# Cross-attention with a recurrent scan on 8 cores: order of the last logits, the program row product, tile 0's turning and the scan input's shift

## The chip, the cores and the metric

The kernel runs on all 8 cores of one Trainium2 chip. The batch of 32 sequences is split evenly, four sequences to a core, and no core talks to another. The metric is the device time in microseconds of the slowest core. A core has a matrix engine (TensorE, PE in the profile, with its weight loads as PEld), a vector engine (VectorE, DVE), a scalar engine with function tables (ScalarE, ACT), GpSimd (POOL) and SyncE (SP), which issues most transfers. Each runs its own list of instructions, and they wait for each other by semaphores.

## What is computed

The reference, cut to what matters, for T = 256, H = 256, 8 heads of 32 and S = 64 states:

```python
x = layernorm(builder_state, g1, beta1)
base_n = layernorm(base_state, g1, beta1)
x = builder_state + mha(x, base_n, W_qkv, b_qkv, W_o, b_o)      # softmax attention, 8 heads
residual = x
xn = layernorm(x, g2, beta2)
U = (xn @ W_in.T + b_in) @ Bmat
def step(s, u_t):
    s = silu(s @ A.T) + u_t
    return (s, s)
_, states = scan(step, zeros, U over t)
x = residual + einsum('tbs,sh->bth', states, Cmat)
mod = program_probs.mean(axis=1) @ W_prog.T + b_prog
return x + mod[:, None, :]
```

## The kernel before, in words

The program has two stages. In the first, for each of the core's four sequences, the inputs are normalised, turned and projected to queries, keys and values, and the attention scores are made twice: once with queries as rows, from which DVE takes a maximum for each row (L524), and once as **logits** with keys as rows (`logits`, L792), to which a second product adds the negated maxima (L796). ACT then takes the exponential of a whole logits unit, 128 x 1024 (L416). In the second stage a scan of 255 steps runs: PE multiplies the last state by A (L1141), ACT applies Silu (L485), and the matrix products of the input at t + 1 are already laid out beside the state, so that one product gives the next argument. Between two steps PE does a fixed small piece of the other work (values, output projection, second layer norm turned, scan input, output), plus a product whose result nobody reads (L931), all by a table over the 32 steps of a tile. Time is cut in 8 tiles of 32 steps for four sequences, so a tile has 128 rows.

PSUM is laid out by hand: three units of four slots each (`unit`, used in turn by scores and logits, pair after pair of heads) and two banks of two slots (`bank`). Logits of one sequence and one group of four heads take two units: heads 0 and 1 in the first, heads 2 and 3 in the second. Each head contracts over 32 rows, so the four heads stand in four different row groups of the array. `take_units` lets PE wait until both units have been read by their former readers.

The change lies where the first stage ends. Every engine's order is written out by hand. PE's order there is: turn tile 0's attention output (L883), turn the maxima of sequence 3's first group (L783), project tile 0 (L892), `logits(3, 0)`, turn the second group's maxima (`maxima(3, 1)`, L783), `logits(3, 1)`, then `setup_last`: the scan input's shift `late_bu` in a slot of unit 2 (L819, L821, eight passes of one column) and the **row product** `late_mod`, the mean of the program probabilities times W_prog, in another slot of unit 2 (L822). After it `first_norm_transposed` turns tile 0's normalised rows into `turn_bank`, which is slot 0 of bank 1 (L899), then come the attention values of three heads of tile 1 (L862), the scan input of tile 0 (`scan_input`, L906), the values of the other five heads, and the scan.

`logits(3, 1)` writes unit 0, last read by DVE's maxima of sequence 3, and unit 1, last read by ACT's exponential of `logits(3, 0)`, first half. Its second product needs the negated maxima as columns, which DVE copies (L531). `setup_last` waits until ACT has read unit 2.

DVE's order there: the residual of tile 0 (L636), its statistics (L638 to L643), the copy of the turned maxima (L531), the normalised rows (L647, after POOL's power L360), the copy of the shift (`setup_shift`, L589), the copy of the turned rows (L654), the scan input with the shift added (L657), and the copy of the row product plus b_prog into `mod` (`setup_rows`, L593). ACT's order: the four exponentials of sequence 3 (L416), one table load for Silu (listed at L485), and the 255 Silus.

The waits that matter in `setup_last` are these:

```python
pe.wait_ge(setup_done, 1)
pe.wait_ge(exp_done, 4 * (B - 1) + 2)
```

Of the kernel before, what the change touches and what calls it, by code (L numbers as in the profile page):

```python
# [16 lines left out]
def xattn_seq_kernel(nc, x, ctx_in, probs, wkvT, wqT, vectors, pack, rows, wprog, out):  # L17
# [8 lines left out]
    B, T, H = x.shape  # L26
# [4 lines left out]
    NG = H // P  # L31
# [11 lines left out]
    with stack:  # L43
# [86 lines left out]
        y_bank = [bank[1][:, 1, :]] + [unit[2][:, 2, :]] * (NK - 1)  # L130
        z_bank = unit[0][0:S, 0, 0:B]
        out_bank = [unit[1][:, 2 * i, :] for i in range(2)]
        late_mod = unit[2][:, 3, :]
        late_bu = unit[2][S:P, 2, 0:1]
        clock_bank = unit[2][P - HD:P, 0:2].rearrange("p a b -> p (a b)")

# [97 lines left out]
        def unit_number(what, s, g, u):  # L234
            return 2 * pairs.index((what, s, g)) + u
# [252 lines left out]
        def _(dve):  # L488
# [96 lines left out]
                    .then_inc(setup_done, 1)  # L585

            def setup_shift():
                dve.wait_ge(setup_psum, 2)
                dve.tensor_copy(bu[S:P, :], late_bu).then_inc(setup_done, 1)  # L589

            def setup_rows():
                dve.wait_ge(rows_in, 16)
                dve.tensor_tensor(mod[:], late_mod, row_in[:, 1], ALU.add).then_inc(setup_done, 1)  # L593

# [54 lines left out]
            def make_input(k):  # L649

                if k == 0:
                    setup_shift()
                dve.wait_ge(x2T_psum, NJ * (k + 1))
                dve.tensor_copy(xn2T[:], turn_bank).then_inc(x2T_done, 1)  # L654

                dve.wait_ge(u_psum, 2 * (k + 1))
                shifted = dve.tensor_scalar(yu[S:P, k].rearrange("p b t -> p (b t)"), u_bank, bu[S:P, :], None, ALU.add)  # L657
                if k == NK - 1:
                    shifted = dve.tensor_scalar(late_yu[S:P], u_bank.rearrange("p (b t) -> p b t", b=B)[:, :, TE:TO],
                                                bu[S:P, :], None, ALU.add)  # L660
                shifted.then_inc(u_done, 1)
# [7 lines left out]

            make_rows(0)  # L670
            make_input(0)
            setup_rows()
            divide(1)
            for k in range(1, NK):
                if k > 1:
# [17 lines left out]
        def _(pe):  # L693
# [5 lines left out]
            def take_bank(what, n):  # L699
# [2 lines left out]
                    pe.wait_ge(*single_read(*bank_before(what, n)))  # L702
                return bank_of(what, n)

            def take_units(what, s, g):

                for u in range(2):
                    i = unit_number(what, s, g, u)
                    if i >= NS:
                        before, s1, g1_ = pairs[(i - NS) // 2]  # L710
                        pe.wait_ge(max_done if before == "scores" else exp_done, 4 * s1 + 2 * g1_ + (i - NS) % 2 + 1)

            def transposes(src, b, halves, normed, by_block):
                for c in range(NC):
# [64 lines left out]
            def maxima(s, g):  # L779
                pe.wait_ge(max_done, 4 * s + 2 * g + 2)  # L780
                dst = take_bank("turned", 2 * s + g)
                for c in range(NC):
                    last = pe.transpose(dst[:, 0, P * c:P * c + P], neg_max[:, g, c], ident[:])  # L783
                last.then_inc(turned_psum, 1)

            def logits(s, g):
                pe.wait_ge(turned_done, 2 * s + g + 1)
                pe.wait_ge(ones_done, 1)
                take_units("logits", s, g)
                for c in range(NC):  # L790
                    for j in range(NJ):
                        pe.matmul(unit_of("logits", s, g, j // 2)[:, 2 * (j % 2) + c],  # L792
                                  kT[s][head_rows(j), g, P * c:P * c + P], qT[s][head_rows(j), g],
                                  start=True, stop=False, tile_position=(HD * j, 0))
                    for j in range(NJ):
                        prod = pe.matmul(unit_of("logits", s, g, j // 2)[:, 2 * (j % 2) + c],  # L796
                                         ones_r[head_rows(j)], neg_maxT[s % 2][head_rows(j), g],
                                         start=False, stop=True, tile_position=(HD * j, 0))
                        if c == NC - 1:
                            prod.then_inc(logit_psum[j // 2], 1)  # L800
# [10 lines left out]
                pe.wait_ge(sel_zero, 1 + B)  # L811
                pe.matmul(dst[0:PR, 1, 0:B], prob_part[:], sel_batch[:], start=True, stop=True).then_inc(setup_psum, 1)

            def setup_last():

                pe.wait_ge(setup_done, 1)
                pe.wait_ge(exp_done, 4 * (B - 1) + 2)
                for k in range(NG):
                    pe.matmul(late_bu, wu_raw[:, k], beta2[:, k:k + 1], start=(k == 0), stop=False)  # L819
                for m in range(NG):  # L820
                    pe.matmul(late_bu, bmat[:, m], b_in[:, m:m + 1], start=False, stop=(m == NG - 1))  # L821
                pe.matmul(late_mod, prob_meanT[:].rearrange("p b t -> p (b t)"), wprogT[:], start=True, stop=True)\  # L822
                    .then_inc(setup_psum, 1)

            def first_scores():

# [69 lines left out]
            def first_norm_transposed():  # L896
                pe.wait_ge(norm2_done, 1)
                for g in range(NG):
                    last = pe.transpose(turn_bank[:, g], xn2[:, P * g:P * g + P], ident[:])  # L899
                last.then_inc(x2T_psum, NJ)  # L900
# [135 lines left out]
                first_project(part)  # L1036
            logits(3, 0)
            maxima(3, 1)
            logits(3, 1)
            setup_last()  # L1040
            first_norm_transposed()
            two_batches(1, 0, range(0, 3))
            scan_input(0, 0)
            scan_input(0, 1)
# [161 lines left out]
```

## Time and profile before

| | us |
|---|---|
| median of 3 runs | 204.12 |
| lowest and highest of them | 203.9 and 204.18 |
| the profiled execution, whole | 204.0 |
| its span on the slowest core | 201.8 |
| spans of the 8 cores | 200.9 to 201.8 |
| first Silu of the scan, on the slowest core | 70.55 |
| last Silu of the scan, on the same core | 198.1 |

The whole time of the profiled execution is 2.2 us more than the span of its slowest core. Times in the views are microseconds from the start of a core's span. In the timeline a row gives the start, the time from the first start to the last end of a group, the engine, the line of the kernel, the operation and what it writes and reads; brackets tell how long the engine had sat idle and what it had waited for. A product of full 32-bit floats shows as two records, one for each pass; "x8" behind four products is therefore no surprise. A record of PE includes the way through the array, so that records overlap.

### The profile page before, as it was taken

To read this page: it belongs to the slowest core of one execution; us is meant where nothing else is said; L and a number is where in the kernel's file an instruction comes from. 1 tells how busy PE (TensorE), PEld (TensorE's weight loads), DVE (VectorE), ACT (ScalarE), POOL (GpSimd) and SP (SyncE) were. 2 spreads that over 40 slices of the span, in tenths; PEclk is the share of its full clock that TensorE was granted. 3 is DMA by queue.
4 is the path that set the end of the run, shared out by engine and by line. 5 is a ranking of instruction groups with operands and counts; after the bars stand their busy time and mean duration, and the time that the engine had idled before them with its cause. 6 is when DMAs were issued, how large, how long until landed. Compare 5 with 4: busy or idle time off the path is not lost.

```text
span 201.8 us, 8236 instructions; the slowest of 8 cores (200.9 to 201.8 us)
## 1 busy us (share of the span) xinstructions
PE 193.2 (96%) x3748; PEld 121.3 (60%) x3748; DVE 68.5 (34%) x191; ACT 80.0 (40%) x318; POOL 32.8 (16%) x43
## 2 busy tenths in 40 slices
PE   6788999999997999999999999999999999999994
PEld 7667777776775756665665556556546547333241
DVE  4664963545369313223123123123113112310000
ACT  2145376657634833333333333333333333333331
POOL 2226489800001010102002002001100200200000
PEclk9999999999999999999999999999999999999999
DMA  4999500000000000000000001001000000000000
GB/s 121 278 267 238 149 0 3 2 0 3 3 3 0 3 3 3 3 4 28 3 12 21 3 5 29 3 3 31 3 3 29 3 3 29 3 0 22 12 0 26
DMA packets 5762, 6.85 MB, mean 34 GB/s; under 512 B 544, under 2 KB 5216, under 8 KB 5728
## 3 DMA queue, kind: packets, MB, share of 16 engines
q1 hardware_dynamic: 5440, 6.19, 11.6%
q8 instruction: 29, 0.48, 1.0%
q10 hardware_dynamic: 288, 0.14, 0.3%
q14 instruction: 5, 0.04, 0.1%
HBM read 5.28 MB, written 1.05 MB: 31 GB/s over the span
## 4 chain that ended last, share of the span: by engine, by line
PE 91%; DMA 2%; ACT 2%; DVE 2%; issue 1%; SPq 0%; DVEq 0%; ACTq 0%
PE unit L931 34%; PE unit L1141 12%; PE bank L862 6%; PE unit L773 4%; PE unit L792 4%; PE bank L938 4%; PE unit L962 4%; PE bank L759 4%; PE bank L738 4%; PE bank L750 4%; DMA x_in<-in_x 2%; PE unit L973 2%; PE bank L906 2%; PE bank L717 1%; PE unit L796 1%
## 5 line engine op out<-in xcount | busy, mean ns | idle before, releaser
L931 PE MATMUL unit<-packed 128*32 128x192 f32 (+3 forms) x508 | 110.8, 311 | 0.0
L485 ACT ACTIVATE yu<-unit 64x4 f32<-64x4 f32 x247 | 42.1, 170 | 81.9 <-PE unit L1141 81.9
L1141 PEld LDWEIGHTS unit<-yu,packed 128*32 128x32 f32 x992 | 35.8, 108 | 55.8 <-ACT yu L485 47.7
L1141 PE MATMUL unit<-yu,packed 128*32 128x4 f32 x992 | 57.5, 183 | 0.1
L931 PEld LDWEIGHTS unit<-packed 128*32 128x32 f32 x508 | 42.6, 110 | 0.0
L862 PE MATMUL bank<-v_aug,probs_exp 128*32 128x33 f32 x896 | 31.6, 202 | 0.0
L360 POOL TENSOR_TENSOR rstd<-rstd,minus_half 128x1 f32<-128x1 f32 x8 | 4.4, 552 | 115.9 <-DVE rstd L643 115.9
L524 DVE TENSOR_REDUCE neg_max<-unit 128x4 f32<-128x1024 f32 x16 | 18.9, 1220 | 4.2 <-PE unit L773 4.1
L862 PEld LDWEIGHTS bank<-v_aug,probs_exp 128*32 128x32 f32 x896 | 19.8, 110 | 0.2 <-issue 0.2
L416 ACT ACTIVATE probs_exp<-unit 128x1024 f32<-128x1024 f32 x16 | 15.8, 1022 | 6.0 <-PE unit L796 6.0
L962 PE MATMUL unit<-packed,oT 128*32 128x128 f32 x224 | 12.3, 281 | 0.0
L792 PE MATMUL unit<-qT,kT 32*128 32x256 f32 x128 | 10.1, 400 | 0.9 <-ACT probs_exp L416 0.9
L773 PE MATMUL unit<-kT,qT 32*128 32x256 f32 x128 | 9.2, 399 | 0.9 <-ACT qT L403 0.6
L654 DVE COPY xn2T<-bank 128x256 f32<-128x256 f32 x8 | 3.4, 424 | 18.3 <-PE bank L938 18.1
L759 PE MATMUL bank<-wkv,cnT 128*128 128x256 f32 x32 | 7.8, 387 | 0.6 <-ACT kT L396 0.6
L325 POOL TENSOR_TENSOR rstd<-rstd,minus_half 128x2 f32<-128x2 f32 x8 | 5.7, 714 | 15.5 <-DVE rstd L511 15.4
L750 PE MATMUL bank<-xnT,wq 128*128 128x256 f32 x32 | 7.7, 385 | 0.4 <-ACT v_aug L410 0.4
L738 PE MATMUL bank<-cnT,wkv 128*128 128x256 f32 x32 | 7.8, 388 | 0.1
L636 DVE TENSOR_TENSOR resid<-unit,resid 128x256 f32<-128x256 f32 x7 | 3.0, 425 | 14.6 <-PE unit L962 14.6
L668 DVE TENSOR_TENSOR out_sb<-unit,resid 128x256 f32<-128x256 f32 x7 | 3.0, 424 | 14.6 <-PE unit L973 14.6
L569 DVE RECIPROCAL rinv<-bank 128x8 f32<-128x8 f32 x7 | 1.5, 207 | 19.0 <-PE bank L862 19.0
L796 PE MATMUL unit<-neg_maxT,ones_r 32*128 32x256 f32 x64 | 7.8, 463 | 0.0
(125 smaller groups left out, 209.8 us busy)
## 6 DMA issues: line engine op xcount, KB each, us to landing
x_in<-in_x SPq DMA_DIRECT2D x4, 256.0 KB, 7.3
resid<-in_x SPq DMA_DIRECT2D x4, 256.0 KB, 10.0
out<-out_sb SPq DMA_DIRECT2D x7, 128.0 KB
c_in<-in_ctx SPq DMA_DIRECT2D x3, 256.0 KB, 7.2
packed<-in_pack SPq DMA_DIRECT2D x1, 736.0 KB, 11.3
wkv<-in_wkvT SPq DMA_DIRECT2D x2, 256.0 KB, 6.2
wq<-in_wqT SPq DMA_DIRECT2D x1, 256.0 KB, 6.5
prob_in<-in_ctxb_2048x SPq DMA_DIRECT2D x1, 256.0 KB, 9.1
```

The source lines that it names most:

```text
L416: act.activation(probs_exp[s][:, NJ * g + 2 * u:NJ * g + 2 * u + 2].rearrange("p j c t -> p (j c) t"), unit_of("logits", s, g, u)[:], ACT. ...
L485: act.activation(state(t)[0:S], z_bank, ACT.Silu).then_inc(y_ready, 1)
L524: dve.tensor_reduce(neg_max[:, g, :, 2 * HD * u:2 * HD * u + 2 * HD:HD].rearrange("p c j -> p j c"), unit_of("scores", s, g, u)[:].rearran ...
L738: last = pe.matmul(dst[:, g], wkv[:, k, P * g:P * g + P], cnT[b % 2][:, k], start=(k == 0), stop=(k == NG - 1))
L750: last = pe.matmul(dst[:, g], wq[:, k, P * g:P * g + P], xnT[b % 2][:, k], start=(k == 0), stop=(k == NG - 1))
L759: last = pe.matmul(dst[:, c], cnT[b % 2][:, k, P * c:P * c + P], wkv[:, k, H:2 * H], start=(k == 0), stop=(k == NG - 1))
L773: prod = pe.matmul(unit_of("scores", s, g, j // 2)[:, 2 * (j % 2) + c], qT[s][head_rows(j), g, P * c:P * c + P], kT[s][head_rows(j), g], s ...
L792: pe.matmul(unit_of("logits", s, g, j // 2)[:, 2 * (j % 2) + c], kT[s][head_rows(j), g, P * c:P * c + P], qT[s][head_rows(j), g], start=Tr ...
L862: prod = pe.matmul(values_v[TO * b:TO * b + TO, h], probs_exp[b][:, h, c, TO * k:TO * k + TO], v_aug[:, b, c, h], start=(c == 0), stop=(c ...
L931: pe.matmul(clock_bank[:, 0:columns], aT2[:, 0:HD], woT[:, 0, 0:columns], start=True, stop=True, tile_position=(0, P - HD))
L962: prod = pe.matmul(y_bank[k][TO * b:TO * b + TO, cols], oT[:, g, TO * b:TO * b + TO], woT[:, g, cols], start=(g == 0), stop=(g == NG - 1), ...
L1141: z = pe.matmul(z_bank[HD * i:HD * i + HD], aT2[:, HD * i:HD * i + HD], state(t - 1), start=True, stop=True, tile_position=(0, HD * i))
```

## The change

Four things are moved, and none is added or left out but waits.

`logits(3, 1)`, the last of the logits, is written two heads at a time: take unit 0, all products of heads 0 and 1, take unit 1, all products of heads 2 and 3. All other logits stay as they were. `setup_last` is split. The row product (`setup_rows`) goes in front of `logits(3, 1)` and writes slot 0 of bank 1 instead of a slot of unit 2. It waits for `x1_done`, as the other slot of that bank holds tile 0's projection, which DVE reads in L636. `first_norm_transposed` follows directly on the logits, behind a new wait for `setup_done` 2, since it writes the slot that the row product stood in. The scan input's shift (`setup_shift`) comes behind it. On DVE the row product's copy comes directly after the normalised rows, and the shift's copy behind the copy of the turned rows. POOL's wait for `setup_done` 3 is not changed, and the third of these is now the shift.

```diff
-        late_mod = unit[2][:, 3, :]
+        late_mod = bank[1][:, 0, :]
 ...
             def setup_shift():
+                dve.wait_ge(setup_psum, 3)
+                dve.tensor_copy(bu[S:P, :], late_bu).then_inc(setup_done, 1)
+
+            def setup_rows():
                 dve.wait_ge(setup_psum, 2)
-                dve.tensor_copy(bu[S:P, :], late_bu).then_inc(setup_done, 1)
-
-            def setup_rows():
                 dve.wait_ge(rows_in, 16)
                 dve.tensor_tensor(mod[:], late_mod, row_in[:, 1], ALU.add).then_inc(setup_done, 1)
 ...
                 if k == 0:
-                    setup_shift()
+                    setup_rows()
                 dve.wait_ge(x2T_psum, NJ * (k + 1))
                 dve.tensor_copy(xn2T[:], turn_bank).then_inc(x2T_done, 1)
+                if k == 0:
+                    setup_shift()
+                    dve.wait_ge(setup_done, 3)
 ...
             make_input(0)
-            setup_rows()
             divide(1)
 ...
             def logits(s, g):
                 pe.wait_ge(turned_done, 2 * s + g + 1)
                 pe.wait_ge(ones_done, 1)
-                take_units("logits", s, g)
+                if (s, g) == (B - 1, NG - 1):
+                    for u in range(2):
+                        take_unit("logits", s, g, u)
+                        logits_of(s, g, [2 * u, 2 * u + 1])
+                else:
+                    take_units("logits", s, g)
+                    logits_of(s, g, range(NJ))
 ...
-            def setup_last():
+            def setup_rows():
 
                 pe.wait_ge(setup_done, 1)
+                pe.wait_ge(x1_done, 1)
+                pe.matmul(late_mod, prob_meanT[:].rearrange("p b t -> p (b t)"), wprogT[:], start=True, stop=True)\
+                    .then_inc(setup_psum, 1)
+
+            def setup_shift():
+
                 pe.wait_ge(exp_done, 4 * (B - 1) + 2)
                 for k in range(NG):
                     pe.matmul(late_bu, wu_raw[:, k], beta2[:, k:k + 1], start=(k == 0), stop=False)
                 for m in range(NG):
-                    pe.matmul(late_bu, bmat[:, m], b_in[:, m:m + 1], start=False, stop=(m == NG - 1))
-                pe.matmul(late_mod, prob_meanT[:].rearrange("p b t -> p (b t)"), wprogT[:], start=True, stop=True)\
-                    .then_inc(setup_psum, 1)
+                    last = pe.matmul(late_bu, bmat[:, m], b_in[:, m:m + 1], start=False, stop=(m == NG - 1))
+                last.then_inc(setup_psum, 1)
 ...
             logits(3, 0)
             maxima(3, 1)
+            setup_rows()
             logits(3, 1)
-            setup_last()
+            pe.wait_ge(setup_done, 2)
             first_norm_transposed()
+            setup_shift()
             two_batches(1, 0, range(0, 3))
```

What stands in a row on PE from the turned maxima of sequence 3's second group to the scan input of tile 0, before (`neg_max` the maxima, `qT,kT` the logits' first product, `neg_maxT,ones_r` their second, `vecs` and `wu_raw` the shift, `prob_meanT` the row product, `xn` tile 0's normalised rows):

```order
L783 MATMUL bank<-ident,neg_max 128x128
L792 MATMUL unit<-qT,kT 128x256 [waits max_done,exp_done,ones_done,turned_done]
L792 MATMUL unit<-qT,kT 128x256 x3
L796 MATMUL unit<-neg_maxT,ones_r 128x256 x4
L792 MATMUL unit<-qT,kT 128x256 x4
L796 MATMUL unit<-neg_maxT,ones_r 128x256 x4
L819 MATMUL unit<-vecs,wu_raw 64x1 [waits exp_done,setup_done]
L819 MATMUL unit<-vecs,wu_raw 64x1
L821 MATMUL unit<-vecs,packed 64x1 x2
L822 MATMUL unit<-wprogT,prob_meanT 128x256
L899 MATMUL bank<-ident,xn 128x128 [waits norm2_done]
```

And now, the same stretch on PE:

```order
L832 MATMUL bank<-wprogT,prob_meanT 128x256 [waits x1_done,setup_done]
L806 MATMUL unit<-qT,kT 128x256 [waits max_done,ones_done,turned_done]
L806 MATMUL unit<-qT,kT 128x256
L810 MATMUL unit<-neg_maxT,ones_r 128x256 x2
L806 MATMUL unit<-qT,kT 128x256 x2
L810 MATMUL unit<-neg_maxT,ones_r 128x256 x2
L806 MATMUL unit<-qT,kT 128x256 [waits exp_done]
L806 MATMUL unit<-qT,kT 128x256
L810 MATMUL unit<-neg_maxT,ones_r 128x256 x2
L806 MATMUL unit<-qT,kT 128x256 x2
L810 MATMUL unit<-neg_maxT,ones_r 128x256 x2
L918 MATMUL bank<-ident,xn 128x128 [waits norm2_done,setup_done]
```

The wait for the exponential has gone from the first of the logits to the first of heads 2 and 3, the row product has come ahead of them all, and the shift (now L839 and L841) stands behind the turned rows.

On DVE, from the normalised rows of tile 0 to its scan input, before:

```order
L647 TENSOR_SCALAR xn<-resid,nmean,rstd 128x256 [waits pool_pow2]
L589 COPY bu<-unit 64x1 [waits setup_psum]
L654 COPY xn2T<-bank 128x256 [waits x2T_psum]
L657 TENSOR_SCALAR yu<-bank,bu 64x128 [waits u_psum]
L593 TENSOR_TENSOR mod<-unit,row_in 128x256 [waits rows_in]
```

And now:

```order
L648 TENSOR_SCALAR xn<-resid,nmean,rstd 128x256 [waits pool_pow2]
L594 TENSOR_TENSOR mod<-bank,row_in 128x256 [waits rows_in,setup_psum]
L655 COPY xn2T<-bank 128x256 [waits x2T_psum]
L589 COPY bu<-unit 64x1 [waits setup_psum]
L661 TENSOR_SCALAR yu<-bank,bu 64x128 [waits u_psum,setup_done]
```

The copy of the row product now stands ahead of the copy of the turned rows, and the shift's behind it, with a wait for the shift in front of the scan input.

## Rows read from the trace of the kernel before

**Rows 1.** The page: head, chain by engine, exponentials (busy us, mean ns | idle before)

```profile
span 201.8 us, 8236 instructions; the slowest of 8 cores (200.9 to 201.8 us)
...
PE 91%; DMA 2%; ACT 2%; DVE 2%; issue 1%; SPq 0%; DVEq 0%; ACTq 0%
...
L416 ACT ACTIVATE probs_exp<-unit 128x1024 f32<-128x1024 f32 x16 | 15.8, 1022 | 6.0 <-PE unit L796 6.0
```

**Rows 2.** Last tile's Silus: count, ns min/median/max, first and last start; core 2

```profile
L485 ACT ACTIVATE late_yu<-unit x8: 170/170/172, 194.5 to 198.1; 64x4 f32<-64x4 f32 x8
```

**Rows 3.** Timeline of core 2, end of the first stage: exponentials, table load, Silu

```profile
64.45 1.94 ACT L416 ACTIVATE probs_exp<-unit 128x1024 f32<-128x1024 f32 x2 [2.25 <-PE unit L796]
...
67.03 1.94 ACT L416 ACTIVATE probs_exp<-unit 128x1024 f32<-128x1024 f32 x2 [0.64 <-PE unit L796]
...
68.98 1.28 ACT L485 ACT_TABLE_LOAD   x1
...
70.55 0.17 ACT L485 ACTIVATE yu<-unit 64x4 f32<-64x4 f32 x1 [0.28 <-PE unit L1141]
```

**Rows 4.** Timeline of core 2's ACT at the program's start

```profile
1.66 1.28 ACT L373 ACT_TABLE_LOAD   x1 [1.66 <-PEq L1188]
2.96 0.20 ACT L373 ACTIVATE table_seed<-table_seed 1x1 f32<-1x1 f32 x1
```

**Rows 5.** Timeline of core 2, around both last logits

```profile
63.02 0.31 PEld L792 LDWEIGHTS unit<-qT,kT 32*128 32x128 f32 x8
...
63.56 0.32 PEld L792 LDWEIGHTS unit<-qT,kT 32*128 32x128 f32 x8
...
64.33 0.20 PEld L783 LDWEIGHTS bank<-ident,neg_max 128*128 128x128 f32 x2 [0.23 <-issue]
...
64.81 0.42 DVE L531 CAST neg_maxT<-bank 128x256 fp32r<-128x256 f32 x1
...
65.49 0.41 DVE L647 TENSOR_SCALAR xn<-resid,nmean,rstd 128x256 f32<-128x256 f32 x1 [0.26 <-POOL rstd L360]
65.59 0.34 PEld L792 LDWEIGHTS unit<-qT,kT 32*128 32x128 f32 x8 [1.06 <-DVE neg_maxT L531]
...
65.94 0.46 PE L796 MATMUL unit<-neg_maxT,ones_r 32*128 32x256 f32 x1
65.95 0.39 PE L792 MATMUL unit<-qT,kT 32*128 32x256 f32 x3
```

**Rows 6.** Timeline of core 2, from the shift to the first product of the scan

```profile
66.93 0.31 PEld L819 LDWEIGHTS unit<-vecs,wu_raw 128*64 128x64 f32 x4 [0.23 <-issue]
...
67.49 0.29 PEld L822 LDWEIGHTS unit<-wprogT,prob_meanT 64*128 64x128 f32 x2
...
68.11 0.20 PEld L899 LDWEIGHTS bank<-ident,xn 128*128 128x128 f32 x2 [0.33 <-issue]
...
68.22 0.16 DVE L589 COPY bu<-unit 64x1 f32<-64x1 f32 x1 [2.32 <-PE unit L822]
68.48 0.46 PEld L862 LDWEIGHTS bank<-v_aug,probs_exp 128*32 128x32 f32 x24 [0.17 <-issue]
...
68.59 0.42 DVE L654 COPY xn2T<-bank 128x256 f32<-128x256 f32 x1 [0.20 <-PE bank L899]
...
69.06 0.14 PEld L906 LDWEIGHTS bank<-xn2T,wu 128*32 128x32 f32 x3
...
69.77 0.36 DVE L657 TENSOR_SCALAR yu<-bank,bu 64x128 f32<-64x128 f32 x1 [0.76 <-PE bank L906]
70.16 0.42 DVE L593 TENSOR_TENSOR mod<-unit,row_in 128x256 f32<-128x256 f32 x1
...
70.28 0.20 PE L1141 MATMUL unit<-yu,packed 128*32 128x4 f32 x2
```

**Rows 7.** Timeline of core 2's PE, where scan input and values stand together

```profile
69.10 0.29 PE L862 MATMUL bank<-v_aug,probs_exp 128*32 128x33 f32 x6
69.20 0.28 PE L906 MATMUL bank<-xn2T,wu 128*32 128x128 f32 x2
```

More of the change, by code:

```diff
@@ L587, in setup_shift @@
             def setup_shift():
-                dve.wait_ge(setup_psum, 2)
+                dve.wait_ge(setup_psum, 3)
                 dve.tensor_copy(bu[S:P, :], late_bu).then_inc(setup_done, 1)
             def setup_rows():
+                dve.wait_ge(setup_psum, 2)
                 dve.wait_ge(rows_in, 16)
@@ L703, in take_bank, with take_unit @@
                 return bank_of(what, n)
+            def take_unit(what, s, g, u):
+                i = unit_number(what, s, g, u)
+                if i >= NS:
+                    before, s1, g1_ = pairs[(i - NS) // 2]
+                    pe.wait_ge(max_done if before == "scores" else exp_done, 4 * s1 + 2 * g1_ + (i - NS) % 2 + 1)
             def take_units(what, s, g):
                 for u in range(2):
[L708 to L711, printed above, removed]
+                    take_unit(what, s, g, u)
             def transposes(src, b, halves, normed, by_block):
@@ L788, in logits, with logits_of @@
                 pe.wait_ge(ones_done, 1)
-                take_units("logits", s, g)
+                if (s, g) == (B - 1, NG - 1):
[5 more added lines that the diff above has]
+                    logits_of(s, g, range(NJ))
+            def logits_of(s, g, heads):
                 for c in range(NC):
-                    for j in range(NJ):
+                    for j in heads:
                         pe.matmul(unit_of("logits", s, g, j // 2)[:, 2 * (j % 2) + c],
@@ L794, in logits @@
                                   start=True, stop=False, tile_position=(HD * j, 0))
-                    for j in range(NJ):
+                    for j in heads:
                         prod = pe.matmul(unit_of("logits", s, g, j // 2)[:, 2 * (j % 2) + c],
```

## The prediction

> **What bounds the kernel now.** I read the page's head and chain first. PE is on 91% of the chain [rows 1], but that share holds two quite different stages, so the next view is where the scan begins and ends: 255 Silus, the first at 70.55 us and the last at 198.1, on the slowest core [rows 2, 3]. That is 127.5 us, 0.50 us a step. Nothing in the change touches a step of the scan, so the question is one only: at what time does the first Silu run? Whatever it gains there, the end gains.
>
> The first Silu has two conditions, and they stand close together. One is ACT's own list: the last pair of exponentials starts at 67.03 and ends at 68.97, the table load follows at 68.98 and takes 1.28, so ACT is free at 70.26 [rows 3]. A first instruction can follow a table load by 0.02 us, as at the program's start (1.66 + 1.28 = 2.94, next at 2.96) [rows 4]. So ACT's list alone would allow 70.28. The other is the chain over PE and DVE: turned rows at 68.11, their copy at 68.59, scan input at 69.06, DVE's sum at 69.77, first product of the scan at 70.28, Silu at 70.55 [rows 6, 3]. This one ends last, by 0.27 us. To see only the longer path and to credit all of its gain would be the mistake here: ACT's list takes over after 0.27 us, and the prediction needs both.
>
> **The change on ACT's list.** The exponential at 67.03 waited for the logits [rows 3], and these started to load at 65.59 [rows 5]. Their two conditions are the maxima's copy on DVE, 64.81 + 0.42 = 65.23, and unit 1, free when the exponential that began at 64.45 has ended, 1.02 later [rows 1], at 65.47. The second came last. With two heads at a time, heads 0 and 1 need only the copy. A load follows a copy by 0.05 us (copy of the turned rows 68.59 + 0.42 = 69.01, load 69.06) [rows 6], which gives 65.28.
>
> Ahead of them now stands the row product. The maxima are turned from 64.33 [rows 5]; a turning of the same shape, of tile 0's rows, took 0.37 us from its load to the load of what followed (68.11 to 68.48) [rows 6]. So the row product loads at 64.70. It took 0.62 us from its load to the next one (67.49 to 68.11) [rows 6], and so it lets go at 65.32. It lies in a wait of PE from 64.70 to 65.28 and sticks out by 0.04. What hides it is that wait; without it 0.62 us would stand on the path. Heads 0 and 1 therefore load at 65.32 in place of 65.59, a gain of 0.27.
>
> From the load of a logits group to its exponential it took 64.45 - 63.02 = 1.43 and 67.03 - 65.59 = 1.44 us [rows 3, 5]. With half the heads it can't be longer for the pair that goes first, as each row group does the same steps as before: 0.54 us for 128 keys (63.02 to 63.56) whether two or four groups work. It might be shorter by a few 0.01 us; I take 1.44. The exponential of unit 0 then starts at 65.32 + 1.44 = 66.76. ACT is free from 64.45 + 1.94 = 66.39, so it isn't in the way. The second exponential starts 0.92 later (1.94 less 1.02) at 67.68; heads 2 and 3, loaded as before at 65.59 when unit 1 comes free, are ready at 67.03. So all of ACT's list moves up by 0.27: table load at 68.71, free at 69.99, first Silu possible at **70.01**.
>
> **The change on the chain over PE and DVE.** Heads 2 and 3 stand in other row groups than 0 and 1, so their steps run beside. Both pairs are through when the second is, as before, and what follows the logits loads at 66.93 [rows 6]. That is now the turning of tile 0's rows, which stood at 68.11: the shift (66.93 to 67.49, 0.56 us) and the row product (0.62 us) have gone from ahead of it, 1.18 in all. Its new wait is for DVE's copy of the row product. The product is through the array before 65.9, DVE's normalised rows end at 65.49 + 0.41 = 65.90 [rows 5], and the copy takes 0.42 (as at 70.16) [rows 6], so 66.32. It is 0.6 us early, and costs nothing; what is queued behind this wait on PE is everything up to the scan, which is why its slack matters.
>
> The copy of the turned rows comes 0.48 after the turning's load (68.11 to 68.59): 67.41 to 67.83, so that the scan input could load at 67.88. But PE has other things ahead of it. The shift loads at 66.93 + 0.37 = 67.30 and takes 0.56, until 67.86. The values of three heads need 0.46 for their loads [rows 6]: 68.32. So the scan input loads at 68.32 at the latest, against 69.06, a gain of 0.74. DVE's copy of the shift started 0.11 after the load of what followed on PE (68.11 to 68.22) and took 0.16 [rows 6]: 67.97 to 68.13 now, well before DVE's sum. From the scan input's load on the steps are as before: 0.71 to DVE's sum, 69.03; 0.51 to the first product, 69.54; 0.27 to the Silu, **69.81** [rows 6, 3].
>
> **The sum.** The first Silu runs at the later of 70.01 and 69.81, so at 70.01: a gain of 0.54 us. Of the chain's 0.74, 0.20 stays unused, and the table load is what ends last then. ACT waits for it with the product ready. The profiled execution's own time is 204.0, so it gives 203.46; it stands 0.12 below the median of the runs shown, and against that median the sum is 204.12 - 0.54 = 203.58, which I round to 203.6. Whatever DVE and POOL do earlier (the row product's copy has gone from 70.16, and so POOL's first sum comes about 2 us earlier) had room before and has more now.
>
> **Bounds of the steps.** Heads 0 and 1 can't load before 65.28, which would add 0.04 to the gain. If PE puts a longer pause between row product and logits, since it goes from one use of its rows to another, every 0.1 us takes as much from ACT's list, until at 65.59 nothing is left of its gain and the first Silu runs at 70.28.
>
> **A rule against the change.** The rows that bear on how two pairs share the array are these: one product of the maxima starts at 65.94, before three of the logits' passes at 65.95 that stand ahead of it in the program, in other row groups [rows 5]; and values in other column groups start at 69.10, before parts of the scan input at 69.20 that stand ahead of them [rows 7]. So groups don't wait for each other, and the forecast goes by that. The Trainium skill, page "TensorE: Matmul & The Clock Gate", section "Part 3: Packing small matmuls — row/col tiling", says that products start and end strictly in program order, and that only weight loads are pulled ahead. By that rule heads 2 and 3 would stand behind all steps of heads 0 and 1 and the change would be worth nothing. The trace does not agree, at both places.
>
> **The rivals.**
>
> *A. The pairs run one after the other.* Two pairs of 2 x 0.54 us each, on half of the array, from 65.32: PE is held until 67.48, plus the 0.23 us between the last step and the next load (64.33 - 63.02 - 1.08) [rows 5], so the turning loads at 67.71, 0.40 earlier than before. The scan input follows 0.37 + 0.56 + 0.46 = 1.39 later, at 69.10, 0.04 later than before. ACT's list moves up by 0.11 only (second exponential at 66.40 + 1.44 = 67.84 in place of 67.95), which doesn't decide. The first Silu runs at 70.59 and the time is 204.16. It is what the rule above gives. Against it are the four rows named there; for it, that no row shows pairs that begin apart. Chance 0.10.
>
> *B. ACT's list gains nothing.* The row product isn't covered, or the loads after it need a pause, and heads 0 and 1 start as late as before. The chain over PE still gains, but ACT is free at 70.26 as now: first Silu 70.28, gain 0.27, time 203.85. For it, that the cover is only 0.58 us for 0.62; against it, that both are durations of the same shape in this trace. Chance 0.13.
>
> *C. Slower: the second pair does not only wait but starts anew.* If each pair costs what a whole group costs from load to next load, 64.33 - 63.02 = 1.31 us, the turning loads at 65.32 + 2.62 = 67.94 and the scan input at 69.33, 0.27 later than before. Then the first Silu runs at 70.82 and the time is 204.4. It decides as soon as the turning loads later than 67.67, for then 1.39 more is past 69.06. Chance 0.04.
>
> *D. More than forecast.* A pair of heads comes through quicker than four heads do, by up to 0.2 us, until the other chain's 0.74 is all of the gain: 203.4. No row shows a pair alone, so this stays open. Chance 0.06.
>
> **How the numbers follow.** My forecast, the table load as the last condition with 203.6 and an own range of 203.4 to 203.8, has 0.67. From 203.3 to 204.0 the range holds it, B and D, 0.86, less some for the spread of three runs (203.9 to 204.18), so about 0.8; A and C are left out. A measurement of this kernel can tell about 0.2%, or 0.41 us, from no change, and the forecast is 0.54, not far beyond. Of its 0.67 I give 0.57 to faster, and with D that is 0.63. Same has the rest of it, B and A, 0.33. Slower has C, 0.04, and that is generous, as its 0.27 us is itself within 0.41.
>
> **What the changed kernel's profile would show.** Taken from the load of the turned maxima, which does not move in itself: the row product 0.37 later, heads 0 and 1 about 1.0 later, heads 2 and 3 about 1.26 later and interleaved with them; the exponential 2.43 later in place of 2.70. The turning of tile 0's rows 2.6 later in place of 3.78. The scan input 4.0 later in place of 4.73. And the first Silu directly behind the table load, within 0.05 us, with no wait for PE between them. The scan stays at 127.5 us. Wrong would be: heads 2 and 3 that start when 0 and 1 are through (A), a first load of the logits later than 1.1 (B), or a Silu that still follows the first product by 0.27.

## The result, and the profile after

| | before | changed |
|---|---|---|
| median of 11 runs, us | 203.85 (203.63 to 204.18) | 203.41 (203.03 to 203.76) |
| profiled execution, whole, us | 204.0 | 203.22 |
| its span on the slowest core, us | 201.8 | 201.1 |
| first Silu, from the load of the turned maxima, us | 6.22 | 5.68 |

The ratio is 0.9975, with a 95% interval of 0.9967 to 0.9983: 0.51 us faster, between 0.35 and 0.67. The forecast was 0.54. The two medians lie 0.44 apart. That the median is 203.41 and not 203.6 comes from the kernel before, whose median is 203.85 over eleven runs where the three shown ahead had given 204.12: less 0.54 that is 203.31. In the runs further below, one execution of the kernel before and one of a later version took 215 us, with the granted clock of one die at 0.82 to 0.85, and are in no comparison. Compared from span to span the change would look like 0.7 us, but the slowest core reaches the end of the first stage at another time in each execution (why, no run shows). So all that follows is counted from one instruction that the change doesn't touch, the weight load for turning the maxima of sequence 3's second group: 64.33 us in [rows 5], 64.12 here. Counted so, the first Silu stood between 6.20 and 6.22 on the cores before and at 5.67 or 5.68 in the changed kernel.

The page of the changed kernel, its head and its chain's shares, to be read against [rows 1]:

```profile
span 201.1 us, 8238 instructions; the slowest of 8 cores (199.6 to 201.1 us)
...
PE 91%; DMA 2%; ACT 2%; DVE 2%; issue 1%; SPq 0%; DVEq 0%; ACTq 0%
```

The shares are the same to a percent. A page can't show a change of half a microsecond in 200; only the stretch around it can. The Silus of core 5, the slowest, by the view of one source line (count, ns, first and last start):

```profile
L485 ACT ACTIVATE yu<-unit x247: 170/171/174, 69.8 to 193.3; 64x4 f32<-64x4 f32 x124
L485 ACT ACTIVATE late_yu<-unit x8: 171/172/172, 193.8 to 197.3; 64x4 f32<-64x4 f32 x8
```

197.3 - 69.8 is 127.5 us, as in [rows 2, 3]: the scan has not changed, and the whole gain lies in when it begins. The timeline of that core up to its first Silu (start, time, engine, line, operation; what the engine waited for in brackets):

```profile
64.12 0.20 PEld L789 LDWEIGHTS bank<-ident,neg_max 128*128 128x128 f32 x2 [0.23 <-issue]
...
64.24 1.94 ACT L416 ACTIVATE probs_exp<-unit 128x1024 f32<-128x1024 f32 x2 [2.26 <-PE unit L810]
...
64.49 0.29 PEld L832 LDWEIGHTS bank<-wprogT,prob_meanT 64*128 64x128 f32 x2 [0.17 <-issue]
...
64.60 0.42 DVE L531 CAST neg_maxT<-bank 128x256 fp32r<-128x256 f32 x1
...
65.11 0.30 PEld L806 LDWEIGHTS unit<-qT,kT 32*128 32x128 f32 x4 [0.33 <-DVE neg_maxT L531]
...
65.60 0.42 DVE L594 TENSOR_TENSOR mod<-bank,row_in 128x256 f32<-128x256 f32 x1
65.65 0.31 PEld L806 LDWEIGHTS unit<-qT,kT 32*128 32x128 f32 x8
...
66.20 0.31 PEld L806 LDWEIGHTS unit<-qT,kT 32*128 32x128 f32 x4
...
66.54 1.94 ACT L416 ACTIVATE probs_exp<-unit 128x1024 f32<-128x1024 f32 x2 [0.36 <-PE unit L810]
...
66.96 0.20 PEld L918 LDWEIGHTS bank<-ident,xn 128*128 128x128 f32 x2 [0.23 <-issue]
...
67.44 0.42 DVE L655 COPY xn2T<-bank 128x256 f32<-128x256 f32 x1 [1.42 <-PE bank L918]
...
67.89 0.40 PEld L881 LDWEIGHTS bank<-v_aug,probs_exp 128*32 128x32 f32 x20
...
68.18 0.11 PEld L925 LDWEIGHTS bank<-xn2T,wu 128*32 128x32 f32 x2
...
68.50 1.28 ACT L485 ACT_TABLE_LOAD   x1
...
68.95 0.36 DVE L661 TENSOR_SCALAR yu<-bank,bu 64x128 f32<-64x128 f32 x1 [0.80 <-PE bank L925]
...
69.46 0.20 PE L1162 MATMUL unit<-yu,packed 128*32 128x4 f32 x2 [0.22 <-DVE yu L661]
...
69.80 0.17 ACT L485 ACTIVATE yu<-unit 64x4 f32<-64x4 f32 x1
```

Four things are to be seen. The last row has no bracket where [rows 3] had "0.28 <-PE": the first Silu runs 0.02 us behind the end of the table load (68.50 + 1.28 = 69.78), and the engine it waited for before is no longer the last. The row product (L832) fills PE's wait, and heads 0 and 1 load at 65.11, 0.09 us after the end of the maxima's copy (64.60 + 0.42), where the forecast had taken 0.05 as the least, so the product sticks out by the 0.04 of the forecast. Heads 2 and 3 don't load when unit 1 comes free (64.24 + 1.02 = 65.26) but at 65.65, in one group of eight with the second half of heads 0 and 1: groups of 4, 8 and 4 loads where [rows 5] had two of 8. And the first product of the scan is at 69.46, 0.34 before its Silu; as a Silu follows a product by 0.27, PE and DVE were 0.07 us early. ACT's list does not feel the late pair: loaded at 65.65, it is ready 1.44 later, at 67.09, and its exponential starts only at 66.54 + 0.92 = 67.46.

### The profile page after: what moved, and what is told of

Its sections match the earlier page's. It is cut to its first block, busy times and chain, and to the rows that moved or that the text cites. A ratio compares the mean times of both kernels' runs of the same rounds, so it can differ in the third digit from the quotient of the medians.

```text
span 201.1 us, 8238 instructions; the slowest of 8 cores (199.6 to 201.1 us)
## 1 busy us (share of the span) xinstructions
PE 193.1 (96%) x3748; PEld 121.2 (60%) x3748; DVE 68.6 (34%) x191; ACT 80.3 (40%) x318; POOL 32.8 (16%) x43
## 4 chain that ended last, share of the span: by engine, by line
PE 91%; DMA 2%; ACT 2%; DVE 2%; issue 1%; SPq 0%; DVEq 0%; ACTq 0%
PE unit L950 34%; PE unit L1162 12%; PE bank L881 6%; PE unit L806 4%; PE unit L779 4%; PE bank L957 4%; PE unit L981 4%; PE bank L765 4%; PE bank L744 4%; PE bank L756 4%; DMA x_in<-in_x 2%; PE unit L992 2%; PE bank L925 2%; PE bank L723 1%; PE bank L789 1%
## 5 line engine op out<-in xcount | busy, mean ns | idle before, releaser
L806 PE MATMUL unit<-qT,kT 32*128 32x256 f32 x128 | 10.6, 400 | 0.0
```

## The experiments

The theory on record is that the first Silu has two conditions, ACT's list (exponentials, table load) and the chain over PE and DVE, and runs with the later one. The rivals are that one of the two was all that counted. Steps are again from the load of the turned maxima.

### Only the split, and only the order

The kernel before with its last logits two heads at a time and nothing else:

```diff
-                take_units("logits", s, g)
+                if (s, g) == (B - 1, NG - 1):
+                    for u in range(2):
+                        take_unit("logits", s, g, u)
+                        logits_of(s, g, [2 * u, 2 * u + 1])
+                else:
+                    take_units("logits", s, g)
+                    logits_of(s, g, range(NJ))
```

> The kernel before with one part of the change: the last logits two heads at a time. All times are from the load of the turned maxima of sequence 3's second group (64.33 us before, 64.12 in the changed kernel), to which the first Silu stood at 6.22 before and at 5.68 in the changed kernel. Theory (two conditions, and loads go in program order): heads 0 and 1 load at 0.95, as their wait is only for the copy, so ACT's list moves up by 0.3 and ACT is free at 5.6. But the second pair's loads stand behind the second half of the first pair's, as they do in the changed kernel, and what follows the logits, the shift, loads 1.85 after the first pair, at 2.80 in place of 2.60. The chain over PE and DVE is therefore 0.2 longer, first Silu at 6.42, time 0.2 us above the kernel before (about 1.001). Rival (ACT's list alone decides): first Silu at 5.95, 0.27 us below the kernel before.

Measured: ratio 1.0025 (1.0014 to 1.0036), slower. The timeline of its slowest core:

```profile
64.09 0.20 PEld L786 LDWEIGHTS bank<-ident,neg_max 128*128 128x128 f32 x2 [0.23 <-issue]
...
65.05 0.30 PEld L803 LDWEIGHTS unit<-qT,kT 32*128 32x128 f32 x4 [0.76 <-DVE neg_maxT L531]
...
68.44 1.28 ACT L485 ACT_TABLE_LOAD   x1
...
70.24 0.20 PE L1152 MATMUL unit<-yu,packed 128*32 128x4 f32 x2
...
70.51 0.17 ACT L485 ACTIVATE yu<-unit 64x4 f32<-64x4 f32 x1 [0.79 <-PE unit L1152]
```

ACT was free at 69.72, that is 5.63, 0.3 earlier than before, and then waited 0.79 us for PE. The first Silu is at 6.42, exactly as the theory had it, 0.20 later than before. Half of the change alone makes the kernel slower, though it does what it is for. The measured time is 0.5 us longer, between 0.3 and 0.7, and only 0.2 of that is in this stretch. It is not in the scan of the traced execution either, which took 127.5 us as before; where the rest lies stays open.

The changed kernel with the split taken back (its condition is never true):

```diff
-                if (s, g) == (B - 1, NG - 1):
+                if False:
```

> The changed kernel with its last logits written as before, four heads behind one wait; all the moves of row product, turning and shift stay. Times from the load of the turned maxima, where the first Silu stood at 6.22 before and 5.68 changed. Theory (two conditions): the logits load at 1.26 again, the exponential at 2.70, ACT is free at 5.93 as before, and the chain over PE and DVE is 0.8 shorter, with the scan input near 3.85. First Silu at 5.95 directly behind the table load, 0.27 us below the kernel before (ratio 0.9987). Rival (the chain over PE and DVE was all that counted, and the split adds nothing): first Silu at 5.68 or earlier, as in the changed kernel, ratio 0.9975 or less.

Measured: ratio 0.9987 (0.9978 to 0.9995). Its slowest core:

```profile
63.66 0.20 PEld L789 LDWEIGHTS bank<-ident,neg_max 128*128 128x128 f32 x2 [0.23 <-issue]
...
66.26 0.20 PEld L918 LDWEIGHTS bank<-ident,xn 128*128 128x128 f32 x2 [0.23 <-issue]
...
68.32 1.28 ACT L485 ACT_TABLE_LOAD   x1
68.76 0.20 PE L1162 MATMUL unit<-yu,packed 128*32 128x4 f32 x2 [0.22 <-DVE yu L661]
...
69.61 0.17 ACT L485 ACTIVATE yu<-unit 64x4 f32<-64x4 f32 x1
```

The product of the scan is at 5.10, 0.85 earlier than before, and waits: the Silu is at 5.95, behind the table load. So 0.27 us of the 0.85 arrive. One part alone gives -0.20, the other 0.27, together 0.54. They don't add up, as the theory of two conditions has it: each part moves ACT's list or the chain over PE and DVE, and the Silu goes by the later one. Neither rival, ACT's list alone or PE and DVE alone, gives both numbers.

### How far apart the two conditions stand

The changed kernel with the scan input's shift computed twice, and, as a run of its own, with the row product computed twice:

```diff
+                for _ in range(2):
-                for k in range(NG):
-                    pe.matmul(late_bu, wu_raw[:, k], beta2[:, k:k + 1], start=(k == 0), stop=False)
+                    for k in range(NG):
+                        pe.matmul(late_bu, wu_raw[:, k], beta2[:, k:k + 1], start=(k == 0), stop=False)
...
+                pe.matmul(late_mod, prob_meanT[:].rearrange("p b t -> p (b t)"), wprogT[:], start=True, stop=True)
```

> The changed kernel with the scan input's shift computed twice, one after the other (the result is the same). That adds 0.5 to 0.56 us to PE between the turning of tile 0's rows and the values of three heads, and nothing to ACT's list. Times from the load of the turned maxima, where the changed kernel's first Silu stands at 5.68. Its first scan product stood 0.34 before that Silu and a Silu follows a product by 0.27, so the chain over PE and DVE had 0.07 us to spare. Theory (the two conditions stand 0.07 apart): first Silu 0.43 to 0.49 later, at 6.11 to 6.17, and it follows its product by 0.27 again; the time is 0.45 us above the changed kernel, near the kernel before. Rival (0.20 or more to spare, as the prediction had it): 0.36 later or less.

```profile
64.42 0.20 PEld L789 LDWEIGHTS bank<-ident,neg_max 128*128 128x128 f32 x2 [0.23 <-issue]
...
68.94 0.11 PEld L926 LDWEIGHTS bank<-xn2T,wu 128*32 128x32 f32 x2
...
70.22 0.20 PE L1163 MATMUL unit<-yu,packed 128*32 128x4 f32 x2 [0.22 <-DVE yu L661]
...
70.49 0.17 ACT L485 ACTIVATE yu<-unit 64x4 f32<-64x4 f32 x1 [0.41 <-PE unit L1163]
```

This is its slowest core. The scan input loads at 4.52 in place of 4.06, 0.46 later, and the Silu is at 6.07 in place of 5.68, 0.39 later, with 0.27 behind its product again. The Silu is a little earlier than the 6.11 to 6.17 expected, as the second shift cost 0.46 us and not 0.5 or more; by its number 0.39 is close to the rival's 0.36. What decides is the difference of the two delays, 0.46 - 0.39 = 0.07 us to spare, and the prediction's 0.20 falls. The time: ratio 1.0006 to the kernel before (0.9987 to 1.0026), near it, as expected; the interval is too wide to tell more.

> The changed kernel with the row product computed twice ahead of the last logits (the result is the same). One such product just fills PE's wait for the turned maxima's copy, so the second has no cover: heads 0 and 1 load about 0.62 us later, at 1.6 from the load of the turned maxima in place of 0.99, and both ACT's list and what follows on PE move by 0.35 to 0.62, since heads 2 and 3 then load beside them. Theory (the cover is used up): unit 0's exponential at 3.05 in place of 2.42, first Silu at 6.3 in place of 5.68, time 0.6 us above the changed kernel and about 0.1 above the kernel before. Rival (part of the wait is still open, 0.2 us or more): first Silu at 6.1 or earlier.

Its slowest core:

```profile
64.38 0.20 PEld L789 LDWEIGHTS bank<-ident,neg_max 128*128 128x128 f32 x2 [0.23 <-issue]
...
64.75 0.29 PEld L832 LDWEIGHTS bank<-wprogT,prob_meanT 64*128 64x128 f32 x2 [0.17 <-issue]
...
65.07 0.40 PEld L833 LDWEIGHTS bank<-wprogT,prob_meanT 64*128 64x128 f32 x2
...
65.80 0.30 PEld L806 LDWEIGHTS unit<-qT,kT 32*128 32x128 f32 x4 [0.33 <-issue]
...
70.49 0.17 ACT L485 ACTIVATE yu<-unit 64x4 f32<-64x4 f32 x1
```

The logits load at 1.42, 0.43 later and not 0.62, so my price for the second product was too high, and the Silu is at 6.11 and not at 6.3. The time is 1.0012 of the kernel before (0.9992 to 1.0031). By its number this run ends at the rival's 6.1. That the whole 0.43 reaches the Silu does not tell the two apart, for an open wait would lie ahead of the load. What does is the pause in front of the logits' load. Here the maxima's copy ended long before it, the pause is put down to "issue", and it is 0.33 us from the end of the last load of the row product (65.07 + 0.40) to 65.80. In the changed kernel, where the pause is put down to the copy, it is 0.33 us too (64.49 + 0.29 to 65.11). So the copy held the logits by nothing more than the product did, and the cover is used up.

### Why heads 2 and 3 come late

The changed kernel with the halves in turn, 0 and 1, then 2 and 3, then both again:

```diff
-                    for u in range(2):
-                        take_unit("logits", s, g, u)
-                        logits_of(s, g, [2 * u, 2 * u + 1])
+                    for c in range(NC):
+                        for u in range(2):
+                            if c == 0:
+                                take_unit("logits", s, g, u)
+                            logits_of(s, g, [2 * u, 2 * u + 1], [c])
```

> The changed kernel, with the last logits in another order: first half of heads 0 and 1, take unit 1, first half of heads 2 and 3, then the second halves. Times from the load of the turned maxima. Theory (weight loads of PE go in program order, and a load that has to wait for its row group holds those behind it): in the changed kernel heads 2 and 3 loaded at 1.54 and not at 1.26, because they stood behind the second half of heads 0 and 1. Now they load at about 1.26, when unit 1 comes free, the turning of tile 0's rows loads at 2.60 in place of 2.84, and the first product of the scan comes 0.15 to 0.25 earlier. The first Silu does not: ACT's table load ends last, 5.68 as in the changed kernel, and the time is the same within 0.1 us. Rival 1 (heads 2 and 3 were held by the wait for their unit or by the array itself): they still load at 1.5 or later and the turning at 2.84. Rival 2 (the chain over PE and DVE ends last in the changed kernel): first Silu at 5.45, 0.2 us faster than the changed kernel.

Measured: ratio 0.9973 (0.9962 to 0.9984), the changed kernel's within its interval. Its slowest core:

```profile
63.78 0.20 PEld L789 LDWEIGHTS bank<-ident,neg_max 128*128 128x128 f32 x2 [0.23 <-issue]
63.91 1.94 ACT L416 ACTIVATE probs_exp<-unit 128x1024 f32<-128x1024 f32 x2 [2.26 <-PE unit L812]
...
64.78 0.50 PEld L808 LDWEIGHTS unit<-qT,kT 32*128 32x128 f32 x8 [0.33 <-DVE neg_maxT L531]
...
65.31 0.51 PEld L808 LDWEIGHTS unit<-qT,kT 32*128 32x128 f32 x8
...
66.28 0.20 PEld L920 LDWEIGHTS bank<-ident,xn 128*128 128x128 f32 x2 [0.23 <-issue]
...
68.77 0.20 PE L1164 MATMUL unit<-yu,packed 128*32 128x4 f32 x2 [0.22 <-DVE yu L661]
...
69.45 0.17 ACT L485 ACTIVATE yu<-unit 64x4 f32<-64x4 f32 x1
```

Now two groups of eight loads, each 0.50 us wide, since heads 2 and 3 follow some 0.2 us after 0 and 1. In the single records they load at 64.98, 0.05 after unit 1 comes free (63.91 + 1.02). The turning loads at 2.50 in place of 2.84, a third of a microsecond earlier and 0.10 more than expected, and the scan's product stands at 4.99 in place of 5.34. The Silu does not move (5.67), as the table load holds it. Both rivals fall: the pair was held neither by its unit nor by the array, but by what was written ahead of it, the second half of heads 0 and 1, and the chain over PE and DVE is not what ends last. The same instructions in another order give the chain over PE and DVE 0.41 us to spare (5.67 less 4.99 and 0.27) in place of 0.07, and the time is no longer for it.

### A version that takes both conditions on

If ACT's list is last by 0.07, a change must shorten both conditions to gain more than that. The row product is in the way of the one (it fills the wait in which the logits could begin) and on the other as well. It goes into two steps of the scan, in four column groups over operands padded with zeros, and heads 0 and 1 do their first product before the maxima are there:

```diff
-        late_mod = bank[1][:, 0, :]
+        late_mod = unit[2][:, 3, :]
...
+                if (s, g) == (B - 1, NG - 1):
+                    take_unit("logits", s, g, 0)
+                    logits_first(s, g, [0, 1], 0)
+                    pe.wait_ge(turned_done, 2 * s + g + 1)
+                    pe.wait_ge(ones_done, 1)
+                    logits_second(s, g, [0, 1], 0)
+                    logits_first(s, g, [0, 1], 1)
+                    logits_second(s, g, [0, 1], 1)
+                    take_unit("logits", s, g, 1)
+                    logits_of(s, g, [2, 3])
...
+                elif at == 9:
+                    setup_rows(0)
+                    keep_clock_tiled(96)
+                elif at == 10:
+                    half_head(2, parts[at])
+                    setup_rows(1)
```

> A further version. The row product is taken out of the stretch altogether: its operands are padded with zeros to 128 rows, it is done in four column groups, half of it in step 9 and half in step 10 of the scan, in place of products whose result nobody reads, and DVE and POOL add it after tile 1's division. In the wait that this opens, heads 0 and 1 of the last logits do their first product before the turned maxima are there, and only their second product waits for the copy. Times from the load of the turned maxima. Theory (two conditions): the first product loads at 0.37, the exponential of unit 0 could start at 1.9, but ACT is only free at 2.06, so its four exponentials stand back to back and the table load ends at 5.3; the turning of tile 0's rows comes at about 2.6, which allows a Silu at 5.35 to 5.45. First Silu at 5.3 to 5.45, 0.25 to 0.4 us below the changed kernel, 0.8 to 0.9 below the kernel before (ratio 0.9955 to 0.996). Rival (the row product was hidden, so nothing is to be had from moving it, and it costs a step of the scan up to 0.2 us): no faster than the changed kernel.

Measured: ratio 0.9978 (0.9965 to 0.9992), less than expected, though the first Silu stood at 5.26. The spans of its slowest core had a median of 200.6 us against 201.4 of the kernel before. What was new lay outside the span: 2.1 or 2.2 us in every run of the kernel before, but 2.6 to 3.6 in six of this version's eleven. So it ran again, beside the changed kernel:

> The further version once more, the row product within the scan. In its first set the spans of its slowest core were 200.3 to 200.7 us, 0.9 below those of the kernel before (201.2 to 202.1), while its times lay from 2.2 to 3.6 us above the span, where the other kernels' lie 2.1 to 2.2 above theirs. If those extra pauses outside the span belong to that set, the time is now 0.8 to 0.9 us below the kernel before, ratio about 0.9957, as first expected. If they belong to this kernel, the ratio is 0.998 again, with the same short spans.

> The changed kernel as it is, on the same chip as the further version and in the same set. First Silu at 5.68 from the load of the turned maxima, ratio 0.9975 to the kernel before. The further version should be below it by 0.38: its first Silu stood at 5.26, and its scan took 0.04 more.

Measured: 0.9965 (0.9948 to 0.9982) for the version and 0.9964 (0.9952 to 0.9976) for the changed kernel, medians 202.79 and 203.00. The version was expected 0.38 below the changed kernel; its spans were 0.3 shorter (medians 200.5 and 200.8), its ratio was the same. Again four of twelve runs took 2.5 to 3.6 us outside their span, and none of the changed kernel's six. Neither of the two plain answers fits, as the extra time is there in some runs and missing in most. What this version does near the program's start that the others don't is the writing of the padding, at 1.85 to 2.3 us. It was moved to 53 us, where DVE waits for PE:

```diff
-            dve.memset(prob_meanT[PR:P], 0.0).then_inc(pad_zero, 1)
-            dve.memset(wprogT[PR:P], 0.0).then_inc(pad_zero, 1)
...
             keep_maxima(2, 1)
+            dve.memset(prob_meanT[PR:P], 0.0).then_inc(pad_zero, 1)
+            dve.memset(wprogT[PR:P], 0.0).then_inc(pad_zero, 1)
             setup_input()
```

> The further version with one thing moved: the zeros that pad the row product's operands are written by DVE at about 53 us, where it waits 3.9 us for PE, and not in the first 2 us of the program. In the two sets of the further version the span was 1.0 us below that of the kernel before, but 10 of 23 undisturbed runs took 2.5 us or more beyond the span of their slowest core, up to 3.6, where all runs of the kernel before took 2.1 or 2.2. If the early writes are the cause, every run now stands 2.1 to 2.3 above its span, time 202.6 to 202.8, 1.0 below the kernel before. If they are not, and something else of this version is, runs with 2.5 or more come again in about four of ten. First Silu at 5.26 from the load of the turned maxima in either case.

Measured: 203.09 us against 203.95 of the kernel before, ratio 0.9953 (0.9939 to 0.9966), the lowest of all. The difference is the 1.0 us expected; 203.09 is above 202.6 to 202.8 because the kernel before was slower in this set. So the version is faster than the kernel before. Against the changed kernel, which did not run in this set, the trace has the Silu 0.41 us earlier, but its intervals, 0.9967 to 0.9983 and 0.9952 to 0.9976, lie higher only with an overlap in the second, so that the whole time gains as much is not shown. All five runs took 2.1 to 2.3 us outside the span. Since ten of the 23 before had taken 2.5 or more, five such runs would come by luck about once in 17 times. But those 23 ran on one chip and these five on another, where the version with the early writes never ran: the chip is a second explanation, and that the early writes are the cause is not shown. Its slowest core:

```profile
64.28 0.20 PEld L791 LDWEIGHTS bank<-ident,neg_max 128*128 128x128 f32 x2 [0.23 <-issue]
64.41 3.77 ACT L417 ACTIVATE probs_exp<-unit 128x1024 f32<-128x1024 f32 x4 [2.26 <-PE unit L824]
...
68.20 1.28 ACT L486 ACT_TABLE_LOAD   x1
...
69.28 0.20 PE L1185 MATMUL unit<-yu,packed 128*32 128x4 f32 x2 [0.22 <-DVE yu L662]
...
69.55 0.17 ACT L486 ACTIVATE yu<-unit 64x4 f32<-64x4 f32 x1
```

The four exponentials stand in one row of 3.77 us, where there were two rows with a gap of 0.36 in between; from the exponentials to the table load ACT's list has no wait left. The table load ends at 69.48 and would allow 69.50; the product of the scan, at 69.28, allows 69.55 and is last: the two conditions are 0.05 apart. Step 10 of the scan took 0.54 in place of 0.50 us, which is all that the row product costs there.

## Where the prediction was right and where not, point by point

**One question, when the first Silu runs.** Right. 127.5 us of scan before and after, and 0.54 us earlier from the anchor, which is the forecast.

**ACT's list.** Right to a few hundredths. Forecast from the anchor: row product 0.37, heads 0 and 1 at 0.99, exponential at 2.43, Silu at 5.68. Measured: 0.37, 0.99, 2.42, 5.68. The cover of the row product, 0.58 us for 0.62, was as thin as it looked, and the pause of 0.33 us, the same with one row product and with two, showed that nothing is left.

**The turning of tile 0's rows at 2.60.** Wrong, 2.84. The step was that heads 2 and 3 load "as before at 65.59 when unit 1 comes free". I had read from [rows 5, 7] that row and column groups don't wait for each other, and took this for the loads as well. They loaded at 1.53, behind the second half of heads 0 and 1. The run with the halves in turn showed this to be the order in the program: written ahead of that half, they loaded at 1.20 and the turning at 2.50. With the split taken back it was at 2.60.

**The scan input at 3.99.** 4.06, and closer only because a second step missed the other way: the values' loads stood 0.46 us in front of the scan input in the sum and 0.29 (67.89 to 68.18) in the trace, since the scan input's loads pass the last four of them, which go to other column groups. Then DVE's sum came 0.77 after the load in place of 0.71. The product of the scan stood at 5.34 in place of 5.21, and the spare time was 0.07 and not 0.20 us.

**Which condition ends last.** Right, the table load, but by less than forecast, and in part by luck. From the turning at 2.84 the forecast's own steps give 2.84 + 1.39 + 0.71 + 0.51 + 0.27 = 5.72 for the Silu, 0.04 behind what the table load allows, a gain of 0.50. It was the second miss that kept the first from showing. Had the pair's lateness been 0.1 us more, the chain over PE and DVE would have been last all the same, and the forecast of 0.54 too high.

**The rivals.** A, the pairs one after the other, did not happen, but a third of its delay did: 2.84 lies between my 2.60 and its 3.38. Order in the program counted, which I had set aside. The Trainium skill, page "TensorE: Matmul & The Clock Gate", section "Part 3: Packing small matmuls — row/col tiling", has products strictly in program order and weight loads pulled ahead of products in flight. The trace bears out the order of starts only in part: the second pair waited its turn behind the first pair's second half, while [rows 5, 7] have starts out of order, by 0.01 and 0.10 us. What I had made of the rule, that one pair stands behind all steps of the other, did not follow: the pairs' steps then ran side by side, as groups of 4, 8 and 4 loads over 1.4 us show. B would have needed the pause between row product and logits to be longer; it was not. C and D did not occur.

**Chances and range.** The measured 0.51 us is outside 0.41, to the side on which 0.63 lay, though the interval begins at 0.35. The range was 203.3 to 204.0, and the middle of it was 0.2 too high, for the kernel before itself had been shown 0.27 higher than it is. The narrower 203.4 to 203.8 has 203.41 only at its edge.

## What to carry to other kernels

Before a stage that starts on two conditions, work out both to the tenth of a microsecond: moving one gains only up to the other, and here one half of the change alone gained 0.27 us, the other half alone lost time, and both together gained 0.54. What waits for a late operand is often only the second of two products, so let the first one run in the wait, and put small work that has no date (the row product) where a product stands whose result nobody reads. Where groups of the array take turns, write their instructions in turn as well: here the loads of one pair of heads were held by the other pair's that were written ahead of them.

## What the runs showed that was not expected

Weight loads that had to wait for their row groups held the loads of other row groups written behind them: 0.39 us passed from the release of the unit to the load (65.26 to 65.65), where the same work in another order took 0.05. Over column groups the scan input's loads did pass the last four of 24. A second product of the same shape cost 0.43 us behind the first, where a single one cost 0.62 between neighbours of other shapes, so some 0.2 us of such a price are paid once and not for each product; that it is the change of shape which costs them was not tried. And in one version up to 1.4 us of device time more than usual lay outside the span of every core, in ten of 23 runs on one chip, and in none of five runs on another chip with two small writes moved from the program's start; which of the two took it away is open.
